# Turning both chunks' row maxima in one step of the attention loop

### What is the reference?

```python
qkv = x @ w_qkv + b_qkv                  # x: (1, 4096, 256)
q, k, v = ...                            # 16 heads, 4096 tokens, 16 channels each
scores = einsum('bqhd,bkhd->bhqk', q, k) * scale
attn = softmax(scores, axis=-1)          # exp(scores - row maximum) / sum
out = einsum('bhqk,bkhd->bqhd', attn, v) @ w_proj + b_proj
```

### What does the change do?

The maxima of both chunks of an iteration are turned together, once per iteration after step 29. `nm_parts` becomes 64 columns wide and is zeroed once: the three parts of the first chunk are at columns 0 to 2, those of the second at columns 32 to 34. Four matmuls with 64 weight columns turn them into rows at partitions 0 and 32 of one bank. ScalarE then copies the two sets of rows one right after the other. The turn after step 15 is gone, and the ring of banks has one place less.

```diff
-    ROW_STEPS = (15, 29)
+    ROW_STEP = 29
+    ROW_AT = 32
...
-        nm_parts = sb("nm_parts", [P, TPC, MROWS], BF16)
+        nm_parts = sb("nm_parts", [P, TPC, 2 * ROW_AT], BF16)
...
-            def split_max(mi):
-
+            def split_max(mi, pair, m):
+
+                parts = nm_parts[:, :, ROW_AT * m:ROW_AT * m + MROWS]
                 pool.wait_ge(negmax_ready, mi + 1 + CREDIT[negmax_ready])
-                pool.wait_ge(mrow_ready, mi + CREDIT[mrow_ready])
+                pool.wait_ge(mrow_ready, pair + CREDIT[mrow_ready])
...
-            def move_max_row(b, c, n, m):
-
-                act.wait_ge(mrow_ready, n + 1 + CREDIT[mrow_ready])
-                bank = s_bank(n // 2 - 1, row_at[m]) if n >= 2 else S_BANK[(m - 2) % SRING]
-                act.activation(q_stack[MROW:MROW + MROWS, b, bass.ds(c * CH, CH)], ps[0:MROWS, bank, :],
-                               ACT.Copy).then_inc(mrow_done, 1)
+            def move_max_row(b, c, turn, m):
+
+                act.wait_ge(mrow_ready, turn + 1 + CREDIT[mrow_ready])
+                bank = s_bank(turn - 1, row_at) if turn >= 1 else S_BANK[-1 % SRING]
+                act.activation(q_stack[MROW:MROW + MROWS, b, bass.ds(c * CH, CH)],
+                               ps[ROW_AT * m:ROW_AT * m + MROWS, bank, :], ACT.Copy).then_inc(mrow_done, 1)
...
-                    if g in ROW_STEPS and next_row:
-                        m = ROW_STEPS.index(g)
-                        move_max_row(next_row[0], next_row[1] + m, it * 2 + (2 + m), m)
+                    if g == ROW_STEP and next_row:
+                        for m in range(2):
+                            move_max_row(next_row[0], next_row[1] + m, it + 1, m)
...
-                    pe.wait_ge(mrow_done, it * 2 + (AHEAD + n + 1 + CREDIT[mrow_done]))
+                    pe.wait_ge(mrow_done, it * 2 + (AHEAD + 2 + CREDIT[mrow_done]))
...
             def max_row(n, bank):
 
-                pe.wait_ge(nmparts_ready, n + 1 + CREDIT[nmparts_ready])
+                pe.wait_ge(nmparts_ready, 2 * n + 2 + CREDIT[nmparts_ready])
                 for i in range(TPC):
-                    last = pe.matmul(ps[0:MROWS, bank, P * i:P * (i + 1)], nm_parts[:, i, :], ident_bf[:, :],
+                    last = pe.matmul(ps[0:2 * ROW_AT, bank, P * i:P * (i + 1)], nm_parts[:, i, :], ident_bf[:, :],
                                      start=True, stop=True)
                 last.then_inc(mrow_ready, 1)
...
-                    if g in ROW_STEPS and following:
-                        m = ROW_STEPS.index(g)
-                        max_row(it * 2 + (AHEAD + m), bank_free(it, row_at[m]))
+                    if g == ROW_STEP and following:
+                        max_row(it + 1, bank_free(it, row_at))
```

More of the change, by code:

```diff
@@ L71, in sandwich_kernel @@
         ring += [("score", 2 * g + a) for a in range(2)]
-        if g in ROW_STEPS:
-            ring.append(("row", ROW_STEPS.index(g)))
+        if g == ROW_STEP:
+            ring.append(("row", 0))
         if g == COMB_STEP:
@@ L77, in sandwich_kernel @@
     score_at = [ring.index(("score", n)) for n in range(2 * KG)]
-    row_at = [ring.index(("row", n)) for n in range(2)]
+    row_at = ring.index(("row", 0))
     comb_at = ring.index(("comb", 0))
@@ L391, in _ @@
             pool.memset(o_sb[:], 1.0).then_inc(consts, 1)
+            pool.memset(nm_parts[:], 0.0).then_inc(consts, 1)
             pool.memset(v_head[:], 0.0).then_inc(consts, 1)
-            pool.wait_ge(consts, 6)
+            pool.wait_ge(consts, 7)
             pool.memset(v_head[:, :, :, D], 1.0).then_inc(consts, 1)
-            pool.wait_ge(consts, 7)
+            pool.wait_ge(consts, 8)
             pool.wait_ge(split_done, 4 * NC + CREDIT[split_done])
@@ L414, in _, with split_pair @@
             copy_v(0, 1)
-            def split_max(mi):
+            def split_max(mi, pair, m):
+                parts = nm_parts[:, :, ROW_AT * m:ROW_AT * m + MROWS]
                 pool.wait_ge(negmax_ready, mi + 1 + CREDIT[negmax_ready])
-                pool.wait_ge(mrow_ready, mi + CREDIT[mrow_ready])
+                pool.wait_ge(mrow_ready, pair + CREDIT[mrow_ready])
                 pool.sem_inc(pool_passed, 1)
-                pool.tensor_copy(nm_parts[:, :, 0], negmax[:, :]).then_inc(pool_own, 1)
+                pool.tensor_copy(parts[:, :, 0], negmax[:, :]).then_inc(pool_own, 1)
                 pool.wait_ge(pool_own, mi * 4 + 1)
-                pool.tensor_tensor(nm_rest[:, 0, :], negmax[:, :], nm_parts[:, :, 0], ALU.subtract).then_inc(pool_own, 1)
+                pool.tensor_tensor(nm_rest[:, 0, :], negmax[:, :], parts[:, :, 0], ALU.subtract).then_inc(pool_own, 1)
                 pool.wait_ge(pool_own, mi * 4 + 2)
                 pool.sem_inc(pool_passed, 1)
-                pool.tensor_copy(nm_parts[:, :, 1], nm_rest[:, 0, :]).then_inc(pool_own, 1)
+                pool.tensor_copy(parts[:, :, 1], nm_rest[:, 0, :]).then_inc(pool_own, 1)
                 pool.wait_ge(pool_own, mi * 4 + 3)
-                pool.tensor_tensor(nm_rest[:, 1, :], nm_rest[:, 0, :], nm_parts[:, :, 1], ALU.subtract).then_inc(pool_own, 1)
+                pool.tensor_tensor(nm_rest[:, 1, :], nm_rest[:, 0, :], parts[:, :, 1], ALU.subtract).then_inc(pool_own, 1)
                 pool.wait_ge(pool_own, mi * 4 + 4)
                 pool.sem_inc(pool_passed, 1)
-                pool.tensor_copy(nm_parts[:, :, 2], nm_rest[:, 1, :]).then_inc(nmparts_ready, 1)
-            with pool.Fori(0, AHEAD) as c:
-                split_max(c)
+                pool.tensor_copy(parts[:, :, 2], nm_rest[:, 1, :]).then_inc(nmparts_ready, 1)
+            def split_pair(pair):
+                for m in range(2):
+                    split_max(pair * 2 + m, pair, m)
+            split_pair(0)
             def next_head(h, b):
@@ L439, in next_head @@
                 copy_v(h + 1, 1 - b)
-                with pool.Fori(0, NC) as c:
-                    split_max(h * NC + c + AHEAD)
+                with pool.Fori(0, PAIRS) as c:
+                    split_pair(h * PAIRS + c + 1)
             with pool.Fori(0, H // NB - 1) as r:
@@ L455, in _ @@
                                pattern=[[-1, 1]], channel_multiplier=1).then_inc(w3_init, 1)
-            with pool.Fori(H * NC - NC + AHEAD, H * NC) as c:
-                split_max(c)
+            with pool.Fori(ITS - PAIRS + 1, ITS) as c:
+                split_pair(c)
             def block_powers(c):
@@ L617, in _ @@
             move_max_row(1, 0, 0, 0)
-            move_max_row(1, 1, 1, 1)
+            move_max_row(1, 1, 0, 1)
             for g in range(LAG):
@@ L1247, in _ @@
             pe.wait_ge(v_evac, 2 * NC + CREDIT[v_evac])
-            max_row(0, S_BANK[-2 % SRING])
             for k in range(LEAD):
@@ L1251, in _ @@
                     max_half(k, e, AHEAD, 1, AHEAD, k % 2)
-            max_row(1, S_BANK[-1 % SRING])
+            max_row(0, S_BANK[-1 % SRING])
             pe.wait_ge(vhead_ready, 1)
```

### Where does the old version spend its time?

How to read it: one execution, slowest core, us unless ns; L and a number is a source line. 1 busy time by engine, 2 the same in 40 slices (tenths; PEclk the granted TensorE clock), 3 DMA queues, 4 the chain that set the end, 5 groups by cost and what they waited for, 6 DMA issues and landing times.

```text
span 3073.9 us, 67679 instructions
## 1 busy us (share of the span) xinstructions
PE 3023.7 (98%) x26807; PEld 1305.0 (42%) x26807; DVE 2802.0 (91%) x3050; ACT 2507.6 (82%) x4604; POOL 242.5 (8%) x793
## 2 busy tenths in 40 slices
PE   8999999999999999999999999999999999999997
PEld 4533333333333333333333333333333333345765
DVE  5599999999999999999999999999999999957776
ACT  6278888888888888888888888888888888874444
POOL 2400000000000000000000000000000000001012
PEclk9789999999999999999999999999999999999999
DMA  7420101010110101010202010101011010000001
GB/s 257 71 42 1 39 5 36 8 29 15 22 22 15 29 12 32 5 39 2 42 1 43 1 39 5 32 12 28 16 22 22 15 29 18 16 1 1 1 8 48
DMA packets 27399, 83.00 MB, mean 27 GB/s; under 512 B 4657, under 2 KB 15649, under 8 KB 24034
## 3 DMA queue, kind: packets, MB, share of 16 engines
q1 hardware_dynamic: 26834, 77.84, 10.9%
q0 software_dynamic: 272, 1.05, 0.1%
HBM read 57.90 MB, written 20.97 MB: 26 GB/s over the span
## 4 chain that ended last, share of the span: by engine, by line
PE 91%; DVE 4%; ACT 2%; issue 1%; POOL 0%; ACTq 0%; POOLq 0%; DVEq 0%
PE ps L1161 44%; PE ps L1170 37%; PE ps L1135 2%; PE ps L1094 2%; PE ps L1108 1%; PE ps L1186 1%; PE ps L1349 1%; PE ps L1086 1%; DVE partial L797 1%; PE ps L1294 1%; PE ps L1179 1%; DVE k_raw L868 1%; DVE q_raw L861 1%; ACT k_raw L642 1%; DVE q_raw L858 1%
## 5 line engine op out<-in xcount | busy, mean ns | idle before, releaser
L797 DVE TENSOR_REDUCE partial<-ps 128x1 f32<-128x1024 f32 x2048 | 2465.1, 1222 | 117.3 <-PE ps L1135 104.7
L568 ACT ACTIVATE work<-ps 128x512 f32<-128x512 f32 x4096 | 2206.9, 597 | 312.2 <-PE ps L1161 111.5
L1135 PE MATMUL ps<-k_stack,q_stack 48*128 48x512 f32 x4096 | 1533.0, 453 | 4.7 <-DVE partial L797 4.0
L1161 PE MATMUL ps<-q_stack,k_stack 64*128 64x512 f32 x4096 | 1507.8, 448 | 0.5 <-ACT work L568 0.5
L1170 PE MATMUL ps<-work,v_head 128*32 128x256 f32 x16384 | 1296.2, 391 | 0.0
L1161 PEld LDWEIGHTS ps<-q_stack,k_stack 64*128 64x128 f32 x4096 | 628.9, 184 | 812.1 <-ACT work L568 644.4
L1135 PEld LDWEIGHTS ps<-k_stack,q_stack 48*128 48x128 f32 x4096 | 635.7, 187 | 41.2 <-DVE partial L797 40.6
L1170 PEld LDWEIGHTS ps<-work,v_head 128*32 128x32 f32 x16384 | 329.1, 108 | 696.0 <-ACT work L568 595.2
L421 POOL CAST nm_parts<-negmax 128x4 bf16<-128x4 f32 x128 | 24.7, 193 | 2244.5 <-DVE negmax L804 2244.5
L1349 PE MATMUL ps<-k_raw,q_raw 128*128 128x256 f32 x512 | 122.3, 394 | 8.3 <-DVE attn L878 8.3
L560 ACT ACTIVATE q_stack<-ps 3x512 fp32r<-3x512 f32 x128 | 75.1, 587 | 52.5 <-PE ps L1186 49.5
(11 more groups left out here) (126 smaller groups left out, 981.9 us busy)
## 6 DMA issues: line engine op xcount, KB each, us to landing
k_stack<-qk_parts SPq DMA_DIRECT2D x96, 256.0 KB, 4.2
q_stack<-qk_parts SPq DMA_DIRECT2D x96, 256.0 KB, 4.1
qk_parts<-qk_part SPq DMA_DIRECT2D x32, 512.0 KB, 2.8
x_sb<-L_attn_x SPq DMA_DIRECT2D x8, 512.0 KB, 10.3
out<-k_raw SPq DMA_DIRECT2D x4, 512.0 KB, 3.0
out<-v_head SPq DMA_DIRECT2D x3, 512.0 KB, 2.9
k_raw<-L_ffn_aux_values SPq DMA_DIRECT2D x1, 1024.0 KB
work<-L_attn_w_qkv POOLq DMA_DIRECT2D x1, 768.0 KB, 7.9
```

The costliest lines, as they stand in the source:

```text
L568: act.activation(probs[:, g % DEPTH, a, :], ps[:, bank, :], ACT.Exp, scale=SCALE).then_inc(exp_done, 1)
L797: dve.tensor_reduce(partial[:, k // 4, k % 4:k % 4 + 1], ps[:, 2 * slot:2 * slot + 2, :], AX.XY, ALU.max).then_inc(max_used, 1)
L1135: last = pe.matmul(ps[:, 2 * slot + e, :], q_stack[HALF:HALF + ROWS, b1, c * CH + (k // 4) * P:c * CH + (k // 4 + 1) * P], k_stack[HALF:HA ...
L1161: pe.matmul(ps[:, bank, :], k_stack[0:HALF, b, P * g:P * (g + 1)], q_stack[0:HALF, b, at:at + CH], start=True, stop=True).then_inc(s_ready, 1)
```

### What were the times without the change?

| what | value |
|---|---|
| time, median of 3 runs (lowest to highest) | 3077.2 us (3075.67 to 3077.66) |
| the profiled execution: its time / its span in the trace | 3076.01 / 3073.9 us |
| busy: PE (TensorE) / DVE (VectorE) / ACT (ScalarE) | 3023.7 / 2802.0 / 2507.6 us |
| 160 to 2700 us of the span (2540 us, the attention loop): DVE / ACT busy | 2448.28 / 2253.56 us |
| row maxima turned: L1186 matmuls; the mean of one of its weight loads, 3 columns bf16 | 512; 86 ns |
| for comparison: mean of a weight load of L1170, 32 columns f32 | 108 ns |
| rows copied: L560, count and mean | 128, 587 ns |
| exponentials: L568, count and mean | 4096, 597 ns |

### What was predicted before the run?

The prediction took TensorE to set the attention loop's pace, with VectorE following without slack. Its terms, -17 for the removed turn, +27 for the second copy and +2 for wider loads, gave +12 us: 3089 us, between 3066 and 3100 us.

### Faster or slower?

Slower: a run takes 0.66% more time than it did.

The changed kernel takes 3099.2 us (median of 6 runs, 3096.66 to 3100.12) against 3077.62 us of the kernel before, measured again beside it (6 runs). The ratio is 1.0066, with a 95% interval from 1.0053 to 1.0079: 21.6 us slower. The profiled execution after took 3098.35 us, its span is 3096.5 us.

What follows compares the result with a forecast made beforehand.

Steps and rivals of the forecast that it cites:

- One turn less: Attention loop, after step 15: removing one turn per iteration saves VectorE 0.27 us, times 63 iterations, 17 us gained.
- The hold by the second copy: ScalarE's queue before step 31: both scores wait, delaying TensorE and VectorE 0.36 to 0.49 us per iteration, 23 to 31 us lost.
- The wider weights: TensorE's turn: longer weight loads add up to 0.02 us times four, some 0 to 5 us in all.
- The sum: Whole kernel: -17 + 27 + 2 = +12 us, so 3089 us forecast.
- The way to the other side: Step 31's scores not held, or delay caught up at iteration's start: 17 us remain, about 3062 us; chance of faster 0.24.

### Why was the prediction right in direction, and where its sum was short?

The main cause of the loss is the second copy. TensorE computes two score tiles in each of an iteration's 32 steps, into a ring of three PSUM banks, and the turn of the row maxima after step 29 takes a place in that ring. With both chunks turned at once, ScalarE copies two sets of rows back to back (1.20 us instead of 0.59 us). The first score of step 31 waits for the second copy, which frees the bank of the turn, and the second score waits for the first exponential behind the copies. Taking only the second copy out of the changed kernel brought it from 21.6 us above the kernel before to 14.1 us below it; adding only a second copy to the kernel before cost 25.9 us. The prediction named this cause, with the two waits in this order.

- One turn less. It was priced at 0.27 us per iteration, 17 us, taking the turn after step 15 to cost what the one after step 29 costs. The trace before shows that it did: 1.44 and 1.30 us for two steps that take 1.24 us without a turn, and 0.27 us of VectorE. This gain was real, and it is why the changed kernel with one copy is faster than the kernel before.
- The hold by the second copy. This is the step that failed, by its size. It was priced at 0.36 to 0.49 us per iteration, 23 to 31 us, 27 us in the sum. Measured, steps 29 to 31 grew together from 3.97 to 4.57 us, 0.60 us, which is 38 us in 63 iterations; by taking the second copy out it was 35.7 us. Two parts of some 0.1 us each were missing. The prediction let the first exponential behind the copies free its bank after about 0.53 us, a quarter of four in a row (2.10 us); but these overlap, one takes 0.60 us (mean 597 ns), and the second score began 0.65 us after the exponential did (1023.09 to 1023.74). And behind that wait the value products start 0.43 us after the second score, instead of 0.34 us.
- The wider weights. They were priced by the length of a weight load, at most 0.02 us for each of four, 0 to 5 us in all and 2 us in the sum. That is the wrong measure: with weights 32 columns wide (97 ns a load against 85 ns) the kernel before took the same time, 3079.46 against 3078.97 us. At 64 columns the turn no longer begins beside the value products before it, whose weights are 32 columns wide, but near their end: 0.57 us after their start instead of 0.24 us. The step with the turn grew by 0.13 us, from 1.44 to 1.57 us, and the step after it gave 0.06 us back: with both turns of the kernel before made 64 wide the loss was 7.8 us in 126 turns, so 4 us for 63 turns. That this lies within 0 to 5 us is luck. In the changed kernel the traces show not even this on top of the hold: the copies begin 1.70 us after the first score of step 29 with 3 columns and with 64, right behind an exponential, so by this a narrower turn would not have let the second copy end sooner. This is read from the traces; a narrow turn with both sets of rows copied into `q_stack` was not run. The nearest run, the second copy added to the kernel before, lost 25.9 us, but its first copy went to an unused place and began 0.13 us earlier.
- The sum. Forecast -17 + 27 + 2 = +12 us; measured by steps -17 + 38 = +21 us, with the wider turn inside the 38, against 21.6 us on the clock. The run without the second copy splits the 38 us the other way round: -17 + 4 for the wider turn is -13 us, measured 14.1 us faster, and the second copy comes on top with 34 us by steps (4.57 us against 4.03 us for steps 29 to 31), 35.7 us on the clock. Either way it is the hold that exceeds its 23 to 31 us. The time of 3099.2 us was inside the range that ended at 3100 us, but only just.
- The way to the other side, that the delay is caught up at the start of the next iteration, did not come about. There TensorE waits 0.17 us for VectorE in both kernels (at 1018.98 us before, at 1028.05 us after), and VectorE then waits 0.34 us for TensorE in both (at 1021.63 and 1030.70 us): the two are shifted together, and no slack shows between them to make up from.

The Trainium skill, "TensorEngine Tiling (Array Packing)", section "Available Configurations", lists for all 128 rows of the array four tiles of 32 columns or two of 64. By that, a turn of up to 32 columns is one more tile of the kind that the four value products of a step (eight records in the trace) use, and one of 64 columns covers two of them. The traces agree as far as they go: 3 and 32 columns start beside the products, 64 columns near their end. That the tiles are the reason is argued from this, and no width between 32 and 64 was run.

### What carries over to other kernels?

Merging two small steps saves the fixed cost of one of them, here 0.27 us, but it also brings together what follows each; on ScalarE, which here empties a ring of three banks, two 0.59 us copies in a row cost more than the same two copies 14 steps apart. Before merging, follow the ring: which tile waits for the buffer of the merged job, and which for the work queued behind it. Size such a wait by how long one job holds its buffer (0.60 us here), not by its share of a run of overlapping jobs (0.53 us), and follow the one path that ends last: here a delay of 0.13 us in TensorE's turn passed while the longer wait for the copies ran. And price a small matmul between others by when it can start beside its neighbours, not by its own length.

### What did the runs show of the hardware?

ScalarE's exponentials overlapped: four in a row took 2.06 to 2.10 us, while one took 597 ns in the mean, so the buffer of the first came free later than a quarter of the run.

A small matmul's place in TensorE's stream depended on its number of weight columns: loads of 3 or 32 columns began 0.24 us after the start of eight products with 32 weight columns, loads of 64 columns 0.57 us after it, 0.14 us more until the next score. The load itself grew slowly with the columns, 85, 97 and 110 ns for 3, 32 and 64. The Trainium skill, "TensorE: Matmul & The Clock Gate", section "LDWEIGHTS (loading the stationary operand)", puts a load at about the number of columns over 1.2 in ns, which gives estimates of 2.5, 27 and 53 ns; the loads measured here are longer and grow by about 0.4 ns a column ((110 - 85) / 61), and the measurement decides.
